# Three score banks, one count product a round, one eviction a projection, and GpSimd making low parts and one-hots, in an eight-core attention kernel

## What was changed

Scores and probabilities get three slots and a lead of three steps; PSUM is now 3 banks of scores, 2 of sums, 2 of work and one (`PREP`) that counts, gathers and projections share. VectorE sums each head's flags over the tiles before the count, so that TensorE does one product a round. A projection is evicted once, by ScalarE, into `stage`; GpSimd makes the high part as well as the low part from it. The key bias is laid down first, over the whole bank, in one set of matmuls. Of every four one-hots GpSimd makes three and VectorE one, in 12 slots instead of 8. The agenda puts a search beat on every second step, a projection half a step behind, starting at beat 7 instead of 4, and spreads the gather beats over the rest of the stretch; every block of a gather begins a beat, and values have beats of their own.

```diff
@@ -112,46 +112,52 @@
 GATHERS = [(s, hd) for s in SCALES[::-1] for hd in range(HEADS)]
-E_SLOTS = 8
+E_SLOTS = 12
 BEAT_PIECES = 4
...
 def gather_plan():
-    beats, pieces, items = [[]], [], 0
+    beats, pieces, kept = [], [], 0
+    def values(g):
+        beats.append([("values", g, kept)])
     for g, (s, hd) in enumerate(GATHERS):
         for k, (a, e, tiles) in enumerate(s.blocks()):
-            for t, lo, hi in tiles:
-                if len([op for op in beats[-1] if op[0] == "piece"]) == BEAT_PIECES:
+            for i, (t, lo, hi) in enumerate(tiles):
+                if i % BEAT_PIECES == 0:
                     beats.append([])
                 beats[-1].append(("piece", len(pieces)))
-                pieces.append(Piece(g, items, t, (lo, hi), (a, e), t == tiles[0][0], t == tiles[-1][0]))
-            items += 1
+                pieces.append(Piece(g, t, (lo, hi), (a, e), i == 0, i == len(tiles) - 1, kept, len(pieces) % 4 != 3))
+            kept += 1
             if k == 0 and g:
-                beats[-1].append(("values", g - 1, items))
-                items += 1
-    beats.append([("values", len(GATHERS) - 1, items)])
-    return beats, pieces, items + 1
-GATHER_BEATS, GATHER_PIECES, GATHER_ITEMS = gather_plan()
+                values(g - 1)
+                kept += 1
+    values(len(GATHERS) - 1)
+    return beats, pieces, kept + 1
+GATHER_BEATS, GATHER_PIECES, GATHER_KEPT = gather_plan()
+POOL_HOTS = [sum(piece.by_pool for piece in GATHER_PIECES[:p]) for p in range(len(GATHER_PIECES) + 1)]
 SCORE_BEAT, SEARCH_BEAT = 4, 8
 RANK_BEAT = SEARCH_BEAT + len(BITS)
-HOT_BEAT = RANK_BEAT + 2
+HOT_BEAT = RANK_BEAT + 3
 GATHER_BEAT = HOT_BEAT + 1
 BEATS = GATHER_BEAT + len(GATHER_BEATS)
-FIRST_ITEM_BEAT = 4
+FIRST_ITEM_BEAT = 7
+SEARCH_STEPS = 2
 ROUNDS = []
@@ -173,8 +179,8 @@
 ROOM = HEADS * (SCALES[1].QC + BIG.QC)
 RING = 4
-LEAD = 2
-SCORES, SUMS, WORK, SMALL, WIDE_BANK = 0, 2, 4, 6, 7
+SLOTS = LEAD = 3
+SCORES, SUMS, WORK, PREP = 0, 3, 5, 7
 def shifts_before(n):
@@ -220,9 +226,15 @@
             due.append(("turn", r + 1, end + 1))
     for h in range(1, HALVES):
         first = (h - 1) * HALF_ROUNDS
-        begin = 2 * (ROUND_STEP[first] + OUTPUT_STEP) + 1
-        end = 2 * (ROUND_STEP[first + HALF_ROUNDS - 1] - TURN_STEPS)
-        due += [("beat", h, begin + k * (end - begin) // BEATS) for k in range(BEATS)]
+        begin = ROUND_STEP[first] + OUTPUT_STEP + 1
+        end = ROUND_STEP[first + HALF_ROUNDS - 1] - TURN_STEPS
+        middle = begin + SEARCH_STEPS * GATHER_BEAT
+        for k in range(BEATS):
+            step = (begin + SEARCH_STEPS * k if k < GATHER_BEAT else
+                    middle + (k - GATHER_BEAT) * (end - middle) // len(GATHER_BEATS))
+            due.append(("beat", h, 2 * step))
+            if 0 <= k - FIRST_ITEM_BEAT < ITEMS:
+                due.append(("item", h * ITEMS + k - FIRST_ITEM_BEAT, 2 * step + 1))
     due.sort(key=lambda event: event[2])
     return due
...
@@ -589,39 +602,58 @@
...
+            pool.memset(key_b_parts[:], 0.0)
             pool.drain()
...
+            key_parts = [key_b_part[:, k].rearrange("k (g e) -> k g e", e=DH) for k in range(3)]
+            pool.tensor_tensor(key_b_parts[:, :, 0, :], key_parts[0], key_parts[1], ALU.add)
+            pool.drain()
+            pool.tensor_tensor(key_b_parts[:, :, 0, :], key_b_parts[:, :, 0, :], key_parts[2], ALU.add)
             pool.drain()
             pool.sem_inc(key_bias_ready, 1)
...
+            def item(n):
+                h, i = divmod(n, ITEMS)
+                pool.wait_ge(staged, n + 1)
+                if i < len(KV_ITEMS):
+                    s, t = KV_ITEMS[i]
+                    tiles = by_head(kv_tiles(s, t, 2))
+                    high, low = tiles[:, :, 0:2 * DH], tiles[:, :, 2 * DH:]
+                    whole = stage[0:s.P, n % 2, :].rearrange("p (g o) -> p g o", o=2 * DH)
+                else:
+                    s, c = Q_ITEMS[i - len(KV_ITEMS)]
+                    at = token(s, h % B, c)
+                    high, low = q_high[:, at:at + s.QC], q_low[:, at:at + s.QC]
+                    whole = stage[:, n % 2, 0:s.QC]
+                pool.tensor_copy(high, whole)
+                pool.drain()
+                pool.tensor_tensor(low, whole, high, ALU.subtract).then_inc(low_ready, 1)
+            def beat(h, k):
+                if k == HOT_BEAT:
+                    pool.wait_ge(place_ready, h + 1)
+                if HOT_BEAT <= k < HOT_BEAT + len(GATHER_BEATS):
+                    for op in GATHER_BEATS[k - HOT_BEAT]:
+                        if op[0] != "piece" or not GATHER_PIECES[op[1]].by_pool:
+                            continue
+                        piece = GATHER_PIECES[op[1]]
+                        s, hd = GATHERS[piece.g]
+                        if op[1] >= E_SLOTS:
+                            pool.wait_ge(one_hot_used, h * len(GATHER_PIECES) + op[1] + 1 - E_SLOTS)
+                        a, e = piece.span
+                        column = s.group0 + hd
+                        pool.tensor_scalar(one_hot[0:s.P, op[1] % E_SLOTS, 0:e - a], places[0:s.P, a:e],
+                                           place[0:s.P, column, piece.tile:piece.tile + 1], None, ALU.is_equal
+                                           ).then_inc(pool_hot, 1)
+                if k >= GATHER_BEAT:
+                    for op in GATHER_BEATS[k - GATHER_BEAT]:
+                        if op[0] == "values":
+                            s, hd = GATHERS[op[1]]
+                            pool.wait_ge(values_full, h * len(GATHERS) + op[1] + 1)
+                            pool.drain()
+                            pool.memset(K[s.index][3 * DH:3 * DH + 2, h % B, hd, :], SHIFT_UNIT).then_inc(aug_ready, 1)
+                            pool.drain()
             def divide(n):
...
@@ -665,53 +702,46 @@
...
+            def item(n):
+                h, i = divmod(n, ITEMS)
                 b = h % B
...
+                if i == 0:
+                    act.wait_ge(factors_ready, h + 1)
+                act.wait_ge(proj_full, n + 1)
+                if n >= 2:
+                    act.wait_ge(low_ready, n - 1)
+                if i < len(KV_ITEMS):
+                    s = KV_ITEMS[i][0]
+                    act.activation(stage[0:s.P, n % 2, :], ps[0:s.P, PREP, :], ACT.Copy,
+                                   scale=factors[0:s.P, b, 1:2]).then_inc(staged, 1)
+                else:
+                    s = Q_ITEMS[i - len(KV_ITEMS)][0]
+                    act.activation(stage[:, n % 2, 0:s.QC], ps[:, PREP, 0:s.QC], ACT.Identity,
+                                   scale=factors[:, b, 0:1], bias=factors[:, b, 4:5]).then_inc(staged, 1)
+            def beat(h, k):
+                b = h % B
+                for op in GATHER_BEATS[k - GATHER_BEAT] if k >= GATHER_BEAT else []:
+                    if op[0] == "piece":
+                        piece = GATHER_PIECES[op[1]]
+                        if piece.last:
+                            s, hd = GATHERS[piece.g]
+                            a, e = piece.block
+                            act.wait_ge(one_hot_used, h * len(GATHER_PIECES) + op[1] + 1)
+                            act.activation(K[s.index][:, b, hd, a:e], ps[:, PREP, 0:e - a], ACT.Copy
+                                           ).then_inc(gather_kept, 1)
+                    else:
+                        s, hd = GATHERS[op[1]]
+                        act.wait_ge(values_full, h * len(GATHERS) + op[1] + 1)
+                        act.activation(V[s.index][:, b, :, hd * DH:(hd + 1) * DH],
+                                       ps[:, PREP, 0:s.KT * DH].rearrange("p (t e) -> p t e", e=DH),
+                                       ACT.Copy, scale=factors[:, b, 3:4]).then_inc(gather_kept, 1)
+                        act.activation(K[s.index][DH:2 * DH, b, hd, :], K[s.index][0:DH, b, hd, :], ACT.Copy
+                                       ).then_inc(copies_made, 1)
             def take_sums(n, pair):
@@ -726,26 +756,33 @@
                 act.activation(sums[half, place_, 0:s.QC], ps[64:128, SUMS + pair, 0:s.QC], ACT.Copy
                                ).then_inc(sums_ready, 1)
...
             for step, (n, pair, kt) in enumerate(STEPS):
                 s, b = PARTS[n][0:2]
                 act.wait_ge(scores_ready, step + 1)
-                if step >= 2:
-                    act.wait_ge(probs_used, step - 1)
-                slot = step % 2
+                if step >= SLOTS:
+                    act.wait_ge(probs_used, step - SLOTS + 1)
+                slot = step % SLOTS
                 rows = s.rows(kt)
                 act.activation(probs[0:rows, slot, :, 0:s.QC],
                                ps[0:rows, SCORES + slot, 0:2 * s.QC].rearrange("p (j n) -> p j n", j=2), ACT.Exp,
                                scale=factors[0:rows, b, 2:3]).then_inc(probs_ready, 1)
                 if step - 2 in ended:
                     take_sums(*ended[step - 2])
```

(124 more changed lines are left out.)

108 lines of the change are left out of this document (19 added, 89 removed).

## What the kernel has to compute

```python
def psa(f, qw, qb, kw, kb, vw, vb, ow, ob):          # f: [B, N, 128], 4 heads of 32
    k = int(N * 0.6)
    Q, K, V = (heads(f @ w + b) for w, b in ((qw, qb), (kw, kb), (vw, vb)))
    scores = jnp.einsum('bhnd,bhmd->bhnm', Q, K) / jnp.sqrt(jnp.float32(d))
    _, idx = jax.lax.top_k(scores.mean(axis=2), k)
    sV = jnp.take_along_axis(V, idx[..., None], axis=2)
    ss = jnp.take_along_axis(scores, idx[:, :, None, :], axis=3)
    aw = jax.nn.softmax(ss, axis=-1)
    o = jnp.einsum('bhnk,bhkd->bhnd', aw, sV)
    return o.transpose(0, 2, 1, 3).reshape(B, N, C) @ ow + ob

# layer 0: x = [2, 128, 48, 48]; sides 12, 24 and 48 (144, 576 and 2304 tokens)
for si, sc in enumerate((4, 2, 1)):
    f = resize_bilinear(_gn(x), 48 // sc, 48 // sc)
    f = tokens(einsum('oc,bchw->bohw', scale_w[si], f) + scale_b[si])
    for li in range(3):
        f = psa(f, ...)
    feats.append(resize_bilinear(image(f), 48, 48))
x = x + batchnorm(conv1x1(concatenate(feats)))
# layer 1: causal attention over 2304 tokens, then a spectral filter with 16 filters
t = t + attn(_ln_t(t)); t = t + ffn(_ln_t(t))
```

## Where the time went without the edit

| what | us |
|---|---|
| median of 3 runs (lowest to highest) | 2720.83 (2711.91 to 2776.84) |
| the profiled execution, its own time | 2714.89 |
| its span (slowest core) | 2713.1 |
| TensorE matmul busy | 2337.1 (86%) |
| VectorE busy | 1893.2 (70%) |
| ScalarE busy | 1348.2 (50%) |
| GpSimd busy | 312.9 (12%) |

### Its profile

How to read it: one execution, slowest core, us unless ns; L and a number is a source line. 1 busy time by engine, 2 the same in 40 slices (tenths; PEclk the granted TensorE clock), 3 DMA queues, 4 the chain that set the end, 5 groups by cost and what they waited for, 6 DMA issues and landing times.

```text
span 2713.1 us, 95769 instructions; the slowest of 8 cores (2699.0 to 2713.1 us)
## 1 busy us (share of the span) xinstructions
PE 2337.1 (86%) x41400; PEld 1283.0 (47%) x41400; DVE 1893.2 (70%) x4966; ACT 1348.2 (50%) x2350; POOL 312.9 (12%) x383
## 2 busy tenths in 40 slices
PE   1777889999899898899988999989999997579799
PEld 0343445444454454544545445454445553223488
DVE  7467568875688765787757887468878862664764
ACT  0223455674556755556555567465677770202122
POOL 1111110001200102000021000210000000014100
PEclk9557999998999989999999999899999998789899
DMA  2000000000000000000000000000000002200132
GB/s 74 1 10 5 9 7 9 8 11 12 7 8 9 8 16 7 6 8 8 15 6 10 8 8 13 7 10 5 9 14 14 12 6 67 45 1 2 44 103 64
DMA packets 65160, 46.66 MB, mean 17 GB/s; under 512 B 31223, under 2 KB 59386, under 8 KB 64186
## 3 DMA queue, kind: packets, MB, share of 16 engines
q1 hardware_dynamic: 62722, 38.91, 5.6%
q10 hardware_dynamic: 2016, 1.62, 0.2%
HBM read 25.93 MB, written 0.29 MB: 10 GB/s over the span
## 4 chain that ended last, share of the span: by engine, by line
PE 63%; DVE 14%; ACT 11%; issue 7%; DVEq 3%; DMA 1%; POOLq 1%; SPq 1%; ACTq 0%; POOL 0%
PE ps L1087 16%; PE ps L842 14%; PE ps L1038 8%; PE ps L1070 7%; ACT probs L742 6%; PE ps L994 5%; PE ps L1308 5%; DVE max_parts L1629 4%; PE ps L935 3%; DVE one_hot L1605 2%; PE ps L896 2%; PE ps L1091 1%; ACT K L712 1%; ACT kv_big L685 1%; POOLq L658 1%
## 5 line engine op out<-in xcount | busy, mean ns | idle before, releaser
L742 ACT ACTIVATE probs<-ps,factors 128x512 f32<-128x512 f32 (+4 forms) x1308 | 864.7, 676 | 463.3 <-PE ps L1070 449.0
L1629 DVE TENSOR_REDUCE max_parts<-ps 128x1 f32<-128x512 f32 (+3 forms) x1488 | 856.7, 606 | 304.4 <-PE ps L1038 291.1
L1087 PE MATMUL ps<-probs,V 128*32 128x256 f32 (+2 forms) x5232 | 807.4, 387 | 132.4 <-ACT probs L742 123.9
L1091 PE MATMUL ps<-probs,ones 128*32 128x256 f32 (+2 forms) x5232 | 817.6, 388 | 0.0
L1038 PE MATMUL ps<-K,q_stack 96*32 96x512 f16 (+3 forms) x5760 | 565.1, 365 | 38.7 <-DVE max_parts L1629 27.2
L1070 PE MATMUL ps<-q_stack,K 98*32 98x256 f16 (+2 forms) x10368 | 539.3, 275 | 3.6 <-DMA q_stack<-shift 3.6
L1070 PEld LDWEIGHTS ps<-q_stack,K 98*32 98x32 f16 x10368 | 290.8, 98 | 226.4 <-issue 38.9
L1087 PEld LDWEIGHTS ps<-probs,V 128*32 128x32 f32 (+1 forms) x5232 | 251.8, 111 | 302.1 <-ACT probs L742 242.7
L1605 DVE TENSOR_SCALAR one_hot<-places,place 128x512 f16<-128x512 f16 (+9 forms) x1008 | 266.8, 335 | 1.0 <-PE ps L994 0.3
L1038 PEld LDWEIGHTS ps<-K,q_stack 96*32 96x32 f16 x5760 | 168.4, 97 | 201.1 <-DVE max_parts L1629 116.2
L1091 PEld LDWEIGHTS ps<-probs,ones 128*32 128x32 f32 (+1 forms) x5232 | 255.2, 110 | 0.0
(11 more groups left out here) (284 smaller groups left out, 2490.3 us busy)
## 6 DMA issues: line engine op xcount, KB each, us to landing
q_stack<-q_high SPq DMA_DIRECT2D x432, 16.0 KB, 1.8
filt<-in_phi SPq DMA_DIRECT2D x64, 108.0 KB, 2.6
m_in<-in_m_plus SPq DMA_DIRECT2D x16, 256.0 KB, 2.8
m_in<-in_m_minus SPq DMA_DIRECT2D x16, 256.0 KB, 3.0
q_stack<-q_low SPq DMA_DIRECT2D x216, 16.0 KB, 1.8
x<-in_x SPq DMA_DIRECT2D x2, 1152.0 KB, 10.5
q_stack<-q_high SPq DMA_DIRECT2D x144, 12.0 KB, 1.8
up_w<-in_up SPq DMA_DIRECT2D x1, 2304.0 KB
```

What stands on the lines that cost most here:

```text
L742: act.activation(probs[0:rows, slot, :, 0:s.QC], ps[0:rows, SCORES + slot, 0:2 * s.QC].rearrange("p (j n) -> p j n", j=2), ACT.Exp, scale= ...
L1087: pe.matmul(ps[DH * j:DH * (j + 1), SUMS + pair, 0:s.QC], V[s.index][0:rows, b, kt, hd * DH:(hd + 1) * DH], probs[0:rows, slot, j, 0:s.QC] ...
L1091: mm = pe.matmul(ps[64 + DH * j:64 + DH * (j + 1), SUMS + pair, 0:s.QC], ones[0:rows, 0:DH], probs[0:rows, slot, j, 0:s.QC], start=kt == 0 ...
L1629: free(dve.tensor_reduce(max_parts[0:s.P, place_, hd * s.QT + qt, k:k + 1], bank()[0:s.P, 0:size], AX, ALU.max))
```

## Forecast, written ahead of the run

TensorE was taken to set the pace in the attention steps, between 350 and 2250 us. 2721 - 93 - 75 + 40 + 45 = 2638, say 2640 us, range 2580 to 2700.

## Measured

Slower: a run takes 7.3% more time than it did.

The changed kernel takes 2916.89 us (median of 4 runs, 2898.48 to 2925.4). Against the kernel before it is 1.0729 times as long, 95% interval 1.0628 to 1.083. The forecast was 2640 us, faster; the side it named as the strongest way to lose, 2790 us, is the side on which it ended, and further out.

A forecast was written before the change was run, and what follows sets the result against it.

The forecast's parts named there:

- the strongest way to lose: In all six halves: GpSimd's comparison takes 1.2 us or more, 126 over 150 us, TensorE waits; about 2790 us, chance 0.08.
- the price of a one-hot on GpSimd: Gather phase: 1.3 to 2.3 ns a column at some 300 columns, 50 to 88 us for 126 one-hots.
- the second step: Gather phase of the other halves: GpSimd's 50 to 88 us fit into 95 steps of about 1.5 us.
- The preparation: First half image, nothing beside it: plus 40 us for GpSimd's one-hots and the one bank, plus 5 for the search.
- The count product: Search rounds after 350 us: eighteen count matmuls become one, saving 17/18 of TensorE's 98.2 us, about 93 us.
- The wait for the exponentials: Attention steps: a third score bank lets ScalarE run three steps ahead, taking 75 us off TensorE's 115.8 us wait.
- The waits at the shared bank: Projections, counts and gathers share one bank; a projection after a count waits for VectorE: plus 40 us.

## Review

### Why the prediction was wrong

**The main cause.** The change moved three of every four one-hots to GpSimd, and that alone cost some 275 us: with all of them back on VectorE and everything else of the change in place, the kernel took 2640 us (0.9705 of before) instead of 2917 us (1.0729). In the kernel before, the same move alone gave 1.0862. Of the 262 us between the two profiled spans, 102 lay in the preparation of the first half image and 163 in the attention steps.

**The step that failed** was the price of a one-hot on GpSimd. Of the 168 one-hots of a half image 126 went there. The prediction had no row for this operation on GpSimd and took 1.3 to 2.3 ns a column from a copy and a cast, at some 300 columns and with nothing fixed on top: 50 to 88 us a half image (87 by its own figures). The trace after shows 2.51 ns a column and 0.28 us on top, 1.56 us for 512 columns, 1143 ns on the mean: 142 us of busy time a half image. The width was low too: by the plan of the pieces the 126 have 43,456 columns, 345 on the mean. The trace before had dearer rows for GpSimd than the two that were used, of operations with two inputs, 2.7 and 2.6 ns a column:

```profile
L657 POOL TENSOR_TENSOR prob_sums<-prob_sums,probs 128x384 f32<-128x384 f32 x45 | 47.0, 1046 | 36.8 <-ACT probs L788 25.9 <-ACT probs L792 7.4
...
L614 POOL TENSOR_TENSOR q_low<-stage,q_high 128x256 f16<-128x256 f32 x54 | 36.1, 669 | 157.4 <-ACT q_high L693 157.4
```

At 345 columns these rates give 113 to 119 us for 126 one-hots, an estimate: nearer, and still too low.

**From this the second step fell.** The prediction said that in the other five half images the work fits into the gather stretch, 95 steps of about 1.5 us or some 142 us, and put 0 us there. The measured 142 us of one-hots fill that room alone, and GpSimd has memsets and divisions beside. The stretch lasts some 130 us when VectorE makes the one-hots (products from 782 to 912 us in that trace). With three quarters on GpSimd it is busy 39 of every 40 us, and the stretch takes 166 us. With half of the one-hots there, 100 us, it was busy 34 of 40 and the attention steps took 1919 us; with three quarters, 2053; with none, 1890. The loss does not grow in step with the share, it begins in earnest where the stretch is full. A smaller part is not capacity: with only a quarter there the attention steps were already 18 us longer and TensorE waited 34 us in them for one-hots of GpSimd. VectorE, slower beside GpSimd as it was, did not set the pace: it was busy 20 of every 40 us. The rival that the prediction named, a comparison of 1.2 us or more and over 150 us a half, 2790 us in all, was this mechanism; the mean of 1.14 us a piece was enough, and the price was some 275 us, not the 150 that lie between 2640 and 2790. Its chance of 0.08 was too small for a price that hung on two rows of other operations.

The Trainium skill, "GPSIMD Engine Reference", section "Key points", calls VectorE structurally about twice as fast in elementwise work. Here the trace shows more, and the measurement decides: 1563 ns against 368 ns for the same one-hot of 512 columns, 4.2 times. The same section of the Trainium skill says that the two share their SBUF interfaces and contend when VectorE's instruction is in a 2-port mode or has two SBUF inputs; no row tells which mode VectorE was in, but its 512-column one-hot did grow dearer: 368 ns with none on GpSimd, 500 ns with a quarter and 577 ns with three quarters of them there.

**The preparation.** Forecast +45 us, measured +112. With the one-hots on VectorE it was +10 (first attention step at 269.2 us against 259.4), of which 3 had come about by the first one-hot (193.4 against 190.5), where +5 was given for the search; the other 102 us are GpSimd's work, for which 40 had been set. The single bank did little harm there: with the one-hots on VectorE, TensorE waited 12.1 us in the gather of the first half image for ScalarE's evictions of keys and 5.1 us for those of values, against 5.2 us for keys before.

**The count product, forecast -93 us.** The time did not fall: with one product for each tile put back (one-hots on VectorE in both) the kernel took 0.9693 of before, against 0.9705. The attention steps, where the 93 us were booked, even took 8 us less with a product for each tile (1882 us against 1890), and the first preparation 12 us more. On TensorE itself the saving was less than booked. The 165 products that are left there are busy for 30 us, 183 ns each, while 2970 close behind each other take 104 us, 35 ns each; so a round with one product costs more than an eighteenth. And TensorE's busy time in the attention steps fell by 39 us only. In the search VectorE feeds each round and reads its result, and the 378 ns flag sum went onto exactly that engine, 50 us of busy time more. This is work moved between two engines that wait for each other, and the prediction booked only one side of it.

**The wait for the exponentials, forecast -75 us of 116.** It vanished (3.9 us after), but this was paid back: with the one-hots on VectorE, TensorE's waits for VectorE, summed over all rows of the waits, are 290 us against 178 before, and those for ScalarE 45 against 156. And the cause given was the smaller one: with two score slots instead of three the kernel was only 33 us slower and the wait 16 us.

**What held, and what was luck.** Without GpSimd's one-hots the change gives 2640 us, a gain of 2.95%. That this is the number forecast is luck: the sum had 40 us for GpSimd in it and would have been 2598 without, 93 and 75 us saved, 40 and 5 added. Measured by stage it was -93 us in the attention steps, +10 in the preparation, +4 behind, -79 in all and not -123. By the runs with two slots and with a count product for each tile, the third slot gave 35 of the 93 and the count product took 8; what gave the other 66 us or so stays open, for the single eviction, the bias laid down at once and the new agenda were not tried alone. The waits at the shared bank are real and larger than the 40 us set for them: in the kernel after the change 43.0 us for a projection that waits for VectorE, 21.5 us for a count that waits for ScalarE's eviction of a projection, and 10.7 us for evictions of keys and values.

### What to carry to other kernels

Before handing work to an idle engine, multiply its time for one by the number that are due in a stretch, and hold this against the length of that stretch; the share of busy time over the whole span (12% here) says nothing of it. Where no row has the operation on that engine, take into the range the dearest rows of the engine, those of other operations too, and a fixed part for each instruction: here a price between 50 and 142 us a half image decided between a free move and a loss of 275 us. And when work moves between two engines that take turns in a loop, as a compare and a count do, a saving on one is only real if the other does not get the same time. Products that follow close on each other cost less each than one that stands alone (35 ns and 183 ns here), so removing 17 of 18 does not remove 17 eighteenths.

### What the runs showed of the hardware

- GpSimd's one-hot (compare with a scalar of each partition, f16 in and out) took 1563 ns for 512 columns and 348 ns for 28, and what VectorE did beside it changed this by 3% at most: the 512-column form took 1569 ns on the mean in the first preparation, where VectorE was busy 15 of 150 us, and 1563, 1581 and 1605 ns over the whole span with three quarters, half and a quarter of the one-hots on GpSimd. VectorE took 368 ns.
- VectorE paid for the company more than GpSimd did: 368 ns for the same form with none of the one-hots on GpSimd, 500 with a quarter, 499 with half, 577 with three quarters.
- In the first preparation the granted clock of TensorE stayed at 0.50, the 1.2 GHz level, as long as it waited for GpSimd between products:

```profile
200.00:350.00 150.00, 70.16 (x232) 16.40 (x231) 15.40 (x39) 24.21 (x45) 143.84 (x134) 0.50 0.00 0
```
```profile
195.00:232.00 37.00, 26.34 (x183) 14.13 (x181) 33.55 (x148) 13.13 (x20) 3.80 (x3) 0.95 0.02 4
```

The first row is the kernel after the change, busy 70 of 150 us; the second is the gather of the kernel with all one-hots on VectorE, busy 26 of 37 us, where 0.95 was granted. The products with one-hots were longer at the lower clock, a median of 500 ns against 326 for the largest image size; that this cost the kernel nothing is read from the chain, which runs through GpSimd there, and was not tried.
